# The gate half of a Mamba block's in-projection, moved to later beats of the slot, in a two-layer language-model tower

**Trace summary.** How to read it: one execution, slowest core, us unless ns; L and a number is a source line. 1 busy time by engine, 2 the same in 40 slices (tenths; PEclk the granted TensorE clock), 3 DMA queues, 4 the chain that set the end, 5 groups by cost and what they waited for, 6 DMA issues and landing times. The chain is left out here.

```text
span 12501.8 us, 153816 instructions
## 1 busy us (share of the span) xinstructions
PE 10648.4 (85%) x33612; PEld 5566.8 (45%) x33612; DVE 9124.6 (73%) x12055; ACT 7060.9 (56%) x12654; POOL 9870.1 (79%) x9216
## 2 busy tenths in 40 slices
PE   5788888888888888888888888888888888888887
PEld 2244444444444444444444444444444444444446
DVE  6877777777777777777777777777777777777771
ACT  4555565655555555555555656556565555555553
POOL 6987887878878787887878878788787887878770
PEclk8898998989989899898989989899898998989986
DMA  3222222222222222222222222222222222222220
GB/s 80 81 72 66 74 70 68 72 66 71 70 69 72 64 73 68 71 73 64 73 65 74 70 68 72 66 72 71 68 73 65 71 71 67 73 65 73 66 67 3
DMA packets 493070, 855.83 MB, mean 68 GB/s; under 512 B 71002, under 2 KB 92224, under 8 KB 492000
## 3 DMA queue, kind: packets, MB, share of 16 engines
q1 hardware_dynamic: 485472, 830.98, 22.8%
q0 software_dynamic: 6528, 13.38, 0.7%
HBM read 825.20 MB, written 18.94 MB: 68 GB/s over the span
## 5 line engine op out<-in xcount | busy, mean ns | idle before, releaser
L717 POOL TENSOR_TENSOR state<-w,bw 128x512 f32<-128x512 f32 x4610 | 5798.9, 1272 | 42.7 <-DVE w L1156 38.9
L430 PE MATMUL y_sum<-state,ident 128*128 128x512 f32 x9216 | 5173.1, 669 | 306.9 <-POOL state L725 254.2
L725 POOL TENSOR_TENSOR state<-state,cw 128x512 f32<-128x512 f32 x3072 | 3905.2, 1271 | 1770.8 <-DVE state L1077 1759.6
L864 ACT ACTIVATE dA<-delta,decay 128x512 f32<-128x512 f32 x4610 | 3172.3, 690 | 2621.5 <-DVE state L1077 1534.2
L1077 DVE TENSOR_TENSOR_SCAN state<-dA,state 128x512 f32<-128x512 f32 x3072 | 3654.5, 1211 | 471.4 <-ACT dA L864 426.2
L430 PEld LDWEIGHTS y_sum<-state,ident 128*128 128x128 f32 x9216 | 1734.6, 210 | 1806.6 <-issue 1245.6
L1077 DVE TENSOR_TENSOR_SCAN dA<-dA,state 128x512 f32<-128x512 f32 x1536 | 1867.5, 1216 | 214.7 <-ACT dA L864 111.8
L404 PE MATMUL side<-spare,in_w 96*128 96x512 f32 x2328 | 1205.1, 643 | 189.2 <-DVE u L1142 166.6
L1142 DVE SCALAR_TENSOR_TENSOR u<-side,conv_w,u 128x508 f32<-128x508 f32 (+2 forms) x873 | 647.9, 742 | 758.2 <-ACT u L923 737.7
L1087 DVE TENSOR_TENSOR state<-dA,cw 128x512 f32<-128x512 f32 x1536 | 1063.0, 692 | 160.6 <-DVE dA L1077 0.5
L1169 DVE TENSOR_REDUCE least<-side 128x4 f32<-128x512 f32 x480 | 329.8, 687 | 822.5 <-PE side L558 761.6
(11 more groups left out here) (160 smaller groups left out, 11515.1 us busy)
## 6 DMA issues: line engine op xcount, KB each, us to landing
bw<-bc_dram SPq DMA_DIRECT2D x1539, 256.0 KB, 3.2
cw<-bc_dram SPq DMA_DIRECT2D x1537, 256.0 KB, 3.2
out_dram<-ht SPq DMA_DIRECT2D x32, 384.0 KB, 2.8
bc_dram<-x_dbl SPq DMA_DIRECT2D x97, 64.0 KB, 1.6
fetched<-in_emb_dram,rows_now POOLq DMA_INDIRECT x136, 3.6
in_w<-in_in_w_dram SPq DMA_DIRECT2D x1, 1152.0 KB
in_w<-in_in_w_dram SPq DMA_DIRECT2D x1, 576.0 KB
out_w<-in_out_w_dram SPq DMA_DIRECT2D x1, 576.0 KB
```

The lines of the kernel that those rows point to most:

```text
L430: pe.matmul(y_sum[m][:, :], ident[:, :], state[n % HRS][:, m, :], start=False, stop=n == NS - 1).then_inc(summed, 1)
L717: pool.tensor_tensor(state[n % HRS][:, m, :], w[s][:, m, :], bw[row % ROWS][:, :], ALU.mult).then_inc(in_ready, 1)
L725: pool.tensor_tensor(state[n % HRS][:, m, :], state[n % HRS][:, m, :], cw[row % ROWS][:, :], ALU.mult).then_inc(weighed, 1)
L864: act.activation(decays_bank(k, ("scan", x))[:, :], delta[s][:, m, :], ACT.Exp, scale=decay[:, l, m, n:n + 1]).then_inc(exp_ready, 1)
```

**Old kernel.**

| what | value |
|---|---|
| time, median of 3 runs | 12490.66 us (12484.48 to 12498.81) |
| the profiled execution's own time | 12503.49 us |
| its span on the core | 12501.8 us |
| mean granted TensorE clock | 0.894 |
| PE busy | 10648.4 us (85%) |
| POOL busy | 9870.1 us (79%) |
| DVE busy | 9124.6 us (73%) |
| ACT busy | 7060.9 us (56%) |

**Computes.**

```python
xz = x @ in_proj_w                       # 192 -> 2 x 384: the scan's input and the gate
xr, res = jnp.split(xz, 2, axis=-1)
xr = silu(conv(xr) + conv_b)             # causal, 4 taps, by channel
x_dbl = xr @ x_proj_w
dt, Bm, Cm = jnp.split(x_dbl, [DT_RANK, DT_RANK + D_STATE], axis=-1)
delta = softplus(dt @ dt_proj_w + dt_proj_b)
y = _selective_scan(xr, delta, -exp(A_log), Bm, Cm, D)   # 16 states for each of 384 channels
return y * silu(res) @ out_proj_w        # the gate is used only here, after the scan
```

**Modification.** The in-projection's three blocks of the scan's input stay at beats 15, 17 and 19 of the slot. The gate's three blocks move from beats 16, 18 and 20 to beats 24, 28 and 32, with their copies a beat behind, among the dt blocks (26, 27, 29) and the softplus (now 30, 33, 39). The gate's Silu moves to beat 22 of the next slot, where it follows that slot's Silu of `u` under the same table. The transposed x gets a buffer of its own, `xT`. GpSimd makes scan inputs three beats ahead in place of two (`LEAD`), `STORE` and `NEXT_ROWS` come one or two beats earlier, and the beats of the tail's work are rearranged.

```diff
-LEAD, LAG = 2, 3
+LEAD, LAG = 3, 3
-IN, IN_COPY, CONV = (15, 17, 19, 16, 18, 20), (16, 18, 20, 17, 19, 21), (17, 19, 21)
+IN, IN_COPY, CONV = (15, 17, 19), (16, 18, 20), (17, 19, 21)
+GATES, GATES_COPY = (24, 28, 32), (25, 29, 33)
-NEXT_ROWS = 20
+NEXT_ROWS = 19
-STORE = 27
+STORE = 25
-SOFT = (29, 33, 39)
+SOFT = (30, 33, 39)
-EX, HE, ML = 0, 41, 108
-GATE, GATE_COPY, GATE2, TOP, TOP_EXP = 8, 9, 10, (12, 15, 19), (14, 18)
-QK, QK_COPY = (13, 14, 15, 16), (14, 15, 16, 17)
-EV, EV_COPY, QC = (12, 14), (13, 15), 17
+EX, HE, ML = 0, 41, 107
+GATE, GATE_COPY, GATE2, TOP, TOP_EXP = 8, 9, 10, (11, 13, 17), (12, 16)
+QK, QK_COPY = (12, 13, 14, 15), (13, 14, 15, 16)
+EV, EV_COPY, QC = (10, 12), (12, 13), 16
-YT, YT_COPY, PROJ, PROJ_ADD = (35, 36), (36, 37), (39, 40), (40, 41)
-Q, Q_COPY = (7, 8, 9, 10, 12, 13), (8, 9, 10, 11, 13, 14)
-V, V_COPY = (7, 8), (8, 9)
+YT, YT_COPY, PROJ, PROJ_ADD = (35, 36), (36, 38), (39, 40), (40, 41)
+Q, Q_COPY = (7, 8, 9, 10, 12, 14), (8, 9, 10, 12, 13, 15)
+V, V_COPY = (14, 15), (15, 16)
-HYT, HYT_COPY, HPROJ, HPROJ_ADD = (60, 62), (61, 63), (64, 65), (66, 67)
-HID, HID_COPY, GELU = (9, 11, 12, 13, 14, 15), (10, 12, 13, 14, 15, 16), 17
-FFN, FFN_ADD, OUTPUT = (18, 19), (21, 23), 24
+HYT, HYT_COPY, HPROJ, HPROJ_ADD = (60, 61), (61, 62), (63, 64), (65, 66)
+HID, HID_COPY, GELU = (9, 10, 12, 13, 14, 16), (10, 11, 13, 14, 15, 17), 18
+FFN, FFN_ADD, OUTPUT = (19, 20), (23, 24), 25
...
-        xT = spare[:, :, :].rearrange("p m n -> p (m n)")[0:KC, 0:CH * N].rearrange("p (k n) -> p k n", n=N)
+        xT = sb("xT", [KC, CH, N])
...
-                if beat in IN:
-                    m = IN.index(beat)
+                if beat in IN + GATES:
+                    m = (IN + GATES).index(beat)
...
+                if beat in GATES_COPY:
+                    m = GATES_COPY.index(beat)
+                    copy(name + ("in", MB + m), gate[s][:, m, :])
                 if beat == SILU:
-                    emptied(*[name + ("in", m) for m in range(2 * MB)])
+                    ready = [name + ("in", m) for m in range(MB)]
+                    if k:
+                        r_, s_, _ = group_of(k - 1)
+                        ready += [(r_, (k - 1) % SLOTS, "in", MB + m) for m in range(MB)]
+                    emptied(*ready)
                     act.activation(u[:, :, :], u[:, :, :], ACT.Silu).then_inc(u_ready, 1)
-                    act.activation(gate[s][:, :, :], gate[s][:, :, :], ACT.Silu).then_inc(gate_ready, 1)
+                    if k:
+                        act.activation(gate[s_][:, :, :], gate[s_][:, :, :], ACT.Silu).then_inc(gate_ready, 1)
                     act.preload_act_table_set(EXP_SET)
```

More of the change, by code:

```diff
@@ L918, in before @@
                     m = IN_COPY.index(beat)
[L919 to L926, removed]
-                if beat == SILU:
-                    emptied(*[name + ("in", m) for m in range(2 * MB)])
+                    if m == 0:
+                        act.wait_ge(summed, upto(i, SLOTS * BEATS, (k - 1) * BEATS + MB))
+                    tile, _ = take(name + ("in", m))
+                    act.activation(u[:, m, :], tile[:, :], ACT.Identity, bias=conv_b[:, l, m:m + 1],
+                                   scale=conv_w[:, l, m, 3:4]).then_inc(tap_ready, 1)
+                if beat in GATES_COPY:
+                    m = GATES_COPY.index(beat)
+                    copy(name + ("in", MB + m), gate[s][:, m, :])
+                if beat == SILU:
+                    ready = [name + ("in", m) for m in range(MB)]
[3 more added lines that the diff above has]
+                    emptied(*ready)
                     act.activation(u[:, :, :], u[:, :, :], ACT.Silu).then_inc(u_ready, 1)
-                    act.activation(gate[s][:, :, :], gate[s][:, :, :], ACT.Silu).then_inc(gate_ready, 1)
+                    if k:
+                        act.activation(gate[s_][:, :, :], gate[s_][:, :, :], ACT.Silu).then_inc(gate_ready, 1)
                     act.preload_act_table_set(EXP_SET)
```

**After the run.** Faster: a run takes 1.5% less time than it did.

The changed kernel takes 12300.53 us (median of 4 runs, 12300.21 to 12301.44) against 12488.7 us: a ratio of 0.9848, 95% interval 0.9831 to 0.9865, so 1.5% or about 190 us faster (188 us by the medians). The forecast was 330 us.

What follows compares the result with a forecast made beforehand. The prediction took PE to set the pace around the in-projection: 495 us leave there, 165 come back among dt and softplus, so 330 us off, 12160 us, with 11850 to 12480 as the range.

Steps and rivals of the forecast that it cites:

- PE sets the pace in the in-projection: In the beats around the in-projection, PE, busy 28.04 of 30 us, bounds the slot; DVE and POOL wait.
- 495 us leave the old place: Three gate blocks, 1.72 us of PE each, leave the in-projection's stretch: 5.2 us a slot, 495 us in 96 slots.
- A third comes back, 165 us: In beats 24 to 33 PE's 8 idle us could take the blocks, but a third of the gain, 165 us, returns.
- The chain through dt and softplus as the price: In beats 24 to 33, dt, softplus and delta chain through ACT and DVE; every block or copy put between costs something.
- The tail's beats as worth nothing: The sum, 495 - 165 = 330 us, held no term for the tail's rearranged beats.
- The lead as worth little: POOL's longer lead is worth little, since DVE seldom waits for its inputs; no us given.
- The way to the other side: Gate blocks delay dt and softplus, POOL waits for PE's sums: 1.5 us a slot lost, 12640 us; slower 0.15.

**Why the direction was right and the size too large.**

A slot is 48 beats, one scan step each, and there are 96 slots in the span; the tail is the work after the Mamba blocks, placed among the same beats. The prediction said: PE sets the pace in the in-projection, and three gate blocks leave it at 1.72 us each, 495 us; a third comes back among dt and softplus, 165 us; the rest is worth little; so 330 us faster, 12160 us. The kernel became 190 us faster, 12300.53 us, inside the range of 11850 to 12480.

**The main cause.** The gate's blocks left beats 16 to 20, where PE's queue set the pace: beats 17 to 22 of a slot fell from 23.97 to 19.41 us (20.23 with the move alone), as short as with no gate blocks at all (19.22). They came back in beats 24 to 32 at almost the price that they had: left out of the kernel before, they save 374 us; left out of the changed kernel, 314 us. The move alone, with the tail and the lead as they were, gave 100 us of the 190. The tail's new beats gave 65 us more; without the move the same beats made the kernel 30 us slower. The lead's 25 us lie inside the uncertainty of 30 us. The other split of the same 190 us is 374 - 314 = 60 us for the place of the blocks and 130 us for the rest of the change, measured with no gate blocks in either kernel. Each of these differences is good to about 30 us. By both splits, about half of the gain or more is not that of the blocks.

**PE sets the pace in the in-projection: right.** With the blocks left out there, beats 17 to 22 fell from 23.97 to 19.55 us. DVE's wait for the bias copy ahead of the convolution, which waits for PE, fell from 737.7 to 418.4 us with the move alone and to 394.4 with the whole change. POOL's wait for scans, 1759.6 us, fell to 1429.5 with the whole change, but only to 1712.6 with the move alone.

**495 us leave the old place: too large.** Leaving the blocks and copies out there saves 374 us, 3.9 us a slot in place of 5.2. That term took one window for all slots. In slots of the window's kind (the first of six in a round) leaving the blocks out shortened the slot by 5.8 us, but in the others by 1.3, 4.5, 5.0, 3.4 and 5.3 (slots 7 to 90).

**A third comes back, 165 us: the step that failed.** The blocks and copies cost 314 us in their new place. The step read 8 us of idle PE out of one window, 37.04 us busy of 45, and took them for room. Not even in slots of that window's kind were they: in beats 22 to 40 the blocks raised PE's busy time only from 42.5 to 43.6 us, at a granted clock of 0.90 in place of 0.82, and the stretch still grew from 50.0 to 53.2 us, so PE's idle time grew with it. By kind of slot (beats 22 to 40, the changed kernel less the same without gate blocks) the blocks cost 3.2, 1.4, 1.0, 5.2, 4.6 and 3.1 us, where PE without them was idle for 7.4, 4.0, 10.9, 5.7, 5.3 and 6.6 us: idle time doesn't tell the price. Part of it is a wait for ACT's softmax in program order (2.22 us ahead of one gate block). The price shows in DVE's waits: that for the tail's scores grew from 698.4 us without the gate's blocks to 860.9 with them, those for decays from 479.8 + 155.7 to 529.7 + 216.7, together 273 us. DVE's idle time as a whole grew by 242 us. What sets the price in each kind of slot stays open.

**Luck in the number.** Between the two kernels beats 22 to 40 grew by only 51.01 - 49.26 = 1.75 us, 168 us in 96 slots. That looks like the 165 us forecast but is not the blocks' price: with no gate blocks in either, the rest of the change makes that stretch 1.76 us shorter (49.68 to 47.92). The two terms that the prediction had, 374 and 314 us as measured, leave 60 us of its 330; the time came out nearer because of parts that its sum put at nothing.

**A rival left open: the clock.** The mean granted clock in beats 22 to 40 rose from 0.880 to 0.941, and PE's busy time there grew by only 1.5 us a slot (43.7 to 45.2), though three blocks of 1.72 us came in. Whether the higher clock is a part of the gain or follows from it, no run separates.

The Trainium skill, "Perfetto Trace Analysis", section "Identifying the Most-Contended Engine", says that the busy share of matmuls is no good measure of how near TensorE is to its roofline. One row of this case's trace agrees: at a granted clock of 0.50 PE was busy for all of the 3.75 us of a block that takes 1.88 at 1.00.

**The chain through dt and softplus as the price: not shown.** With the blocks moved past the softplus, to beats 40, 42 and 44, beats 22 to 40 shrank by 2.6 us a slot and beats 40 to 48 grew by 2.5; the kernel took 12336.23 us. So a place without that chain cost as much. There the blocks cost 5.1, 5.0, 1.6, 4.9, 0.0 and 0.3 us by kind of slot: about 5 us in the two kinds in which the tail held PE for nearly all of the time, nothing in the fifth, where PE was busy 5.31 of 11.10 us, but 5.0 us in the second, where PE was idle just as long (busy 13.93 of 19.73 us). In that kind ACT's copy, in program order, waited 5.38 us for a late block, and the decays behind it made DVE's scan wait 3.30 us.

The Trainium skill, "Perfetto Trace Analysis", section "Optimization Strategy", says that interleaving regimes with different busiest engines may improve performance. Here the blocks at 40, 42 and 44 were nearly free in two kinds of slot of six, and the mean of six gave nothing over beats 24 to 32 (a ratio of 0.9872 against 0.9848).

**The tail's beats as worth nothing: wrong by omission.** The sum had no term for them, and they brought 65 us. They and the move belong together, as the two signs of their effect show (65 us gained with the move, 30 lost without); why, no run shows.

**The lead as worth little: not contradicted.** With the lead put back to two beats the ratio to the kernel before was 0.9868 in place of 0.9848, 25 us with an uncertainty of 30. The reason given, that DVE seldom waits for its inputs, holds for the kernel before (121.3 us of such waits in the whole span). With the new order of work DVE waited 185.9 us for them at a lead of two beats and 35.0 at three, while POOL's own wait for PE's sums rose from 12.3 to 81.9 us.

**The way to the other side.** The prediction feared that POOL, three beats ahead on three state buffers, would wait for PE's sums. The kernel has four such buffers of three beats each (`HRS`, `MB`), and that wait came to 81.9 us in the whole span, from 2.8. Nor does the gate's Silu return in beats 24 to 33, as the prediction had it: it stays at beat 22, one slot later.

**What to carry to other kernels.**

Where software-pipelined slots differ in what else runs in them, price a moved block in every kind of slot: one window's idle time was no room for the others, nor here for its own kind. Leaving the moved work out, once from its old place and once from its new one, measures both prices directly (374 and 314 us here); their difference, set beside the move made alone, shows how much of a gain comes from elsewhere. A new place in the order can be paid for through the engine that must empty the block: an in-order copy that waits for a late matmul holds up all that stands behind it.

**What the runs showed of the hardware.**

A block at the low level of the clock took twice as long, and stood behind idle time of PE. In the changed kernel one gate block (beats 24 to 32, PE's timeline) took 3.75 us where its like take 1.88:

```profile
6062.53 1.88 PE L406 MATMUL side<-xT,in_w 96*128 96x512 f32 x4
...
6075.35 3.75 PE L406 MATMUL side<-xT,in_w 96*128 96x512 f32 x4 [2.22 <-ACT probs L974]
```

The windows just before and during it have these granted clocks (length, busy PE, PEld, DVE, ACT, POOL, clock):

```profile
6072.00:6075.30 3.30, 1.13 (x4) 0.30 (x3) 2.64 (x4) 3.27 (x9) 3.30 (x3) 0.72 0.00 0
6075.35:6079.10 3.75, 3.75 (x5) 1.56 (x6) 1.68 (x3) 0.44 (x1) 1.55 (x2) 0.50 0.38 140
```

At 0.50, 1.2 GHz, PE was busy for the whole 3.75 us, so a busy share counts the slow clock as work. Over the whole span the mean granted clock rose from 0.894 to 0.910 with the change.
